# Five shared-expert batches ahead of the routed experts, instead of one

## The chip, the cores and the metric

The kernel runs on one core of a Trainium2 chip. The metric is the device time of one launch in microseconds (us). The kernel before took 819.09 us, the median of three runs (813.84 to 821.7).

## The reference

The input has 16 batches of 512 tokens with 128 features. An attention-like mixing layer (a scan over the tokens) and a feed-forward layer are each followed by a layer norm and a residual. The feed-forward layer has eight routed experts, two for each token, and eight small shared experts, which are computed together as one of width 512.

```python
x = x + layernorm(attn(layernorm(x)))
flat = layernorm(x).reshape(-1, 128)
top_v, top_i = top_k(softmax(flat @ gate_W.T), 2)
routed = sum over the 2 chosen experts of  gate * ((silu(flat @ w1_e) * (flat @ w3_e)) @ w2_e)
shared = ((silu(flat @ w1_s) * (flat @ w3_s)) @ w2_s) / 8
x = x + layernorm(0.5 * shared + 0.5 * routed)
```

## The kernel before

Stage one runs the 16 batches through a software pipeline: layer norm, mixing scan, second layer norm, routing, and a scatter of every token's row, by GpSimd's indirect DMAs, to the region of its two experts in HBM. In the same steps the expert weights w1 and w3 are split into a high and a low part, so that a full-precision product is three fast matmuls; both parts stay in SBUF until all are split, and are then written to HBM as an image. Stage two goes through 71 slots of 256 rows: it loads the rows and the expert's weights, multiplies up and down, and scatters the results to ys_rows. Stage three does the shared experts batch by batch (four chunks of up and down products, left in PSUM), adds the two routed results y2 of each token, normalizes and stores. One shared batch, batch 0, runs between stages one and two while the last rows are scattered; stage three does the other fifteen, one in each step of a pipeline in which VectorE, ScalarE and GpSimd also combine an earlier batch.

Of the kernel before, what the change touches and what calls it, by code (L numbers as in the profile page):

```python
# [30 lines left out]
P = 128  # L31
# [35 lines left out]
def pipeline(eng, count, skew, step, turn=2, unroll=None, new_turn=lambda: None, tail=0, head=0):  # L67

    unroll = unroll or turn
    first, last = max(head, skew + skew % 2 + 2), count - tail - (count - tail) % 2
    last -= (last - first) % unroll
    for t in range(first):
        step(t, t % turn, t // turn)
    if last > first:
        with eng.Fori(0, (last - first) // unroll) as i:
            new_turn()
            for n in range(first, first + unroll):  # L80
                step(unroll * i + n, n % turn, unroll // turn * i + n // turn)
        new_turn()
    for t in range(last, count + skew):
        step(t, t % turn, t // turn)
# [21 lines left out]
def build(nc, x_d, Wr_d, Wk_d, Wv_d, Wo_d, rmu_d, kmu_d, vmu_d, w_d, u_d,  # L106
# [10 lines left out]
    EARLY, EARLY_SPLIT = 1, 2  # L117
# [25 lines left out]
    with ExitStack() as ctx:  # L143
# [12 lines left out]
        w13h = sb("w13h", [P, E, 2, F], F32R)  # L156
        w13l = sb("w13l", [P, E, 2, F], F32R)
        stage = sb("stage", [P, 2, E // 2, F])

        flat_h, flat_l = (w[:, :, :, :].rearrange("p e n f -> p (e n f)") for w in (w13h, w13l))  # L160
        wbuf = [flat[:, n * WROW:(n + 1) * WROW] for flat in (flat_h, flat_l) for n in range(WB // 2)]
# [107 lines left out]
        fxT = xfT  # L269
# [11 lines left out]
        split_out, wcol_ready, w_in = sem("split_out"), sem("wcol_ready"), [sem(f"w_in{n}") for n in range(WB)]  # L281
# [25 lines left out]
        ysum_ready = sem("ysum_ready")  # L307
        down_done, shared_used = sem("down_done"), sem("shared_used")
# [10 lines left out]
        ps_xT, ps_xfT, ps_r, ps_k, ps_attn, ps_small = (bank[n] for n in (0, 1, 2, 3, 6, 7))  # L319
        ps_v = (bank[4], bank[5])  # L320
# [7 lines left out]
        ps_fg, ps_fu, ps_sh = bank[0:2], bank[2:4], bank[5:7]  # L328
# [6 lines left out]
        def weight(n):  # L335

            half = E // 2
            raw_w = stage[:, n // half % 2, n % half, :]
            if n >= 2 * E:
                return sh_h[:, n - 2 * E, :], sh_l[:, n - 2 * E, :], raw_w  # L340
            return w13h[:, n % E, n // E, :], w13l[:, n % E, n // E, :], raw_w
# [13 lines left out]
        def _(sp):  # L355
# [30 lines left out]
            def image_w13():  # L386
                sp.wait_ge(hi_ready, 2 * E)
                sp.wait_ge(lo_ready, 2 * E)
                for n, flat in enumerate((flat_h, flat_l)):
                    sp.dma_start(wimg_d[:, 2 * F * n:2 * F * (n + 1)].rearrange("(e p) f -> p e f", p=P),  # L390
                                 flat.bitcast(F32).rearrange("p (e f) -> p e f", e=E)).then_inc(split_out, 16)

            def load_f(n, par):

                sp.dma_start(fxT[:, par, :], xfT_d[n * P:(n + 1) * P, :] if isinstance(n, int)
                             else xfT_d[bass.ds(n * P, P), :]).then_inc(f_in[par], 16)

            def load_early(n):
                sp.wait_ge(xfT_out[n], NB // 2 * 16)
                sp.wait_ge(logits_psum, NB - 1 + n)  # L400
                load_f(n, n)

            def mix(t, par, half):
                if isinstance(t, int) and t == MIX_END:
                    load_early(0)
                if t in (6, 8, 10):
                    load_w13(t // 2 - 1)

                c = t - 5
                if within(c, NB):  # L410
                    sp.wait_ge(xfT_ready, c + 1)
                    sp.dma_start(xfT_d[c * P:(c + 1) * P, :] if isinstance(c, int) else xfT_d[bass.ds(c * P, P), :],
                                 xfT[:, 1 - par, :]).then_inc(xfT_out[1 - par], 16)
                if isinstance(t, int) and t == 6:
                    image_w2()
                if t == 12:
                    image_w13()
            pipeline(sp, NB, 5, mix, head=NB)
            for n in range(1, EARLY_SPLIT):
                load_early(n)  # L420
# [8 lines left out]

            sp.wait_ge(table_ready, 1)  # L430
# [17 lines left out]
            def carry(n, par, half):  # L448
# [4 lines left out]
                if within(b, NB):  # L453
                    wait(sp, shared_used, b - 1)
# [7 lines left out]
                if within(n + 2, NB):  # L462
                    sp.wait_ge(fxT_ready, n + 1)
                    load_f(n + 2, par)

            pipeline(sp, NB - 2, 6, carry)
# [4 lines left out]
        def _(pool):  # L471
# [95 lines left out]
            pool.wait_ge(split_out, 32)  # L567
# [40 lines left out]
        def _(act):  # L608
# [20 lines left out]
            def split_f(t, par, half):  # L629
                act.wait_ge(f_in[par], 16 * half + 16)  # L630
                wait(act, fgu_psum, C * (t - 1))
                s.activation(fxTh[:, par, :], fxT[:, par, :], ACT.Copy).then_inc(fxTh_ready, 1)
# [5 lines left out]

            def step(t, q4, _):
# [3 lines left out]
                if t == MIX_END:  # L643
                    split_f(0, 0, 0)
# [43 lines left out]
                for n in splits(t):  # L688
                    if n % (E // 2) == 0:
                        act.wait_ge(w13_in[n // (E // 2)], 32 if n == 2 * E else 16)  # L690
                        act.sem_inc(act_passed, 1)
                    hi, _, raw_w = weight(n)
                    s.activation(hi, raw_w, ACT.Copy).then_inc(hi_ready, 1)
                if within(b, NB):
# [5 lines left out]
                    last.then_inc(an_ready, 1)  # L700

# [3 lines left out]
            act.wait_ge(y_ready, NB)  # L705
            act.wait_ge(v_psum, NB)


            for c in range(C):
                silu(0, c)  # L710
            for b in range(EARLY, EARLY_SPLIT):
                split_f(b, b, 0)
# [31 lines left out]
            def shared(t, par, half):  # L744
                m, r = t - 1, t - 3

                has_m = within(m, NB) and not early(m, EARLY)
# [14 lines left out]
                if has_m:  # L762
                    silu(m, 1)
                last = part(range(J // 2, J))
# [4 lines left out]
                if within(t, NB) and not early(t, EARLY_SPLIT):  # L769
                    split_f(t, par, half)  # L770
# [3 lines left out]
            pipeline(act, NB, 3, shared)  # L774

        @block.tensor
        def _(pe):
# [23 lines left out]
            def shared_down(b, q, c):  # L801
                pe.wait_ge(fh_ready, C * b + (c + 1))
                if c == 0:
                    wait(pe, shared_used, b - 1)
# [3 lines left out]
                last.then_inc(down_done, 1)  # L808

            def step(t, q4, _):  # L810
# [36 lines left out]
                if isinstance(t, int) and t == MIX_END:  # L847
                    pe.wait_ge(lo_ready, 2 * E + 2)
                    pe.wait_ge(exps_ready, NB)
                    pe.wait_ge(fxT_ready, 1)  # L850
                    shared_up(0, 0, 0)
# [20 lines left out]
            pe.wait_ge(an_ready, NB)  # L872
            pe.wait_ge(w2s_ready, 1)
            for c in range(1, C):
                shared_up(0, 0, c)
                shared_down(0, 0, c - 1)
            shared_down(0, 0, C - 1)


# [44 lines left out]
            def shared(m, par, half):  # L924
                has_m = within(m, NB) and not early(m, EARLY)
                if has_m:
                    pe.wait_ge(fxT_ready, m + 1)
                    shared_up(m, par, 0)
                if within(m - 1, NB) and not early(m - 1, EARLY):
                    shared_down(m - 1, 1 - par, C - 1)  # L930
                if has_m:
                    for c in range(1, C):
                        shared_up(m, par, c)
                        shared_down(m, par, c - 1)

            pipeline(pe, NB, 1, shared)

        @block.vector
        def _(dve):
# [48 lines left out]
            def split_f(t, par):  # L988
# [4 lines left out]
            def hidden(m, c):  # L993
                dve.wait_ge(fsilu, C * m + (c + 1))
                wait(dve, down_done, C * m + (c - 1))
                v.tensor_tensor(fh[:, c % 2, :], ps_fu[c % 2][:, :], fsg[:, c % 2, :], ALU.mult).then_inc(fh_ready, 1)  # L996

            def step(t, q4, _):
# [176 lines left out]
                if isinstance(t, int) and t == MIX_END:  # L1175
                    dve.wait_ge(w2s_in, 16)
                    v.tensor_scalar(w2s[:, :, :], w2s[:, :, :], 0.5 / NS, None, ALU.mult).then_inc(w2s_ready, 1)
                    split_f(0, 0)


                for has, *parts in (
                        (has_b, m_vb), (has_r, residual), (has_b, m_aprev), (has_r, (third_stats, 0), (third_stats, 1),
                        (third_stats, 2), (third_stats, 3)), (has_b, m_ekcnt), (has_r, third_aggr),
                        (has_b, m_cnt, m_wkv, m_y), (has_c, r_max, r_diff), (has_m, m_bprev),
# [24 lines left out]
            assert EARLY == 1 and C == 4  # L1209
            hidden(0, 0)  # L1210
# [11 lines left out]
            hidden(0, 1)  # L1222
# [4 lines left out]
            hidden(0, 2)  # L1227
# [12 lines left out]
            hidden(0, 3)  # L1240
            for b in range(EARLY, EARLY_SPLIT):
                split_f(b, b)
# [40 lines left out]
            def combine(t, par, half):  # L1283
                m, b, r = t - 1, t - 2, t - 3
                acc_own = Own(dve, own["acc"], J + 2, b)
                has_b = within(b, NB)
                def shared(c):
                    if within(m, NB) and not early(m, EARLY):
                        hidden(m, c)


                def sums():
                    dve.wait_ge(down_done, C * (b + 1))
# [3 lines left out]
                                                ps_sh[par].rearrange("p (j d) -> p j d", d=D), ALU.add))  # L1297
# [8 lines left out]
                woven = has_b and not early(b, EARLY)  # L1306
                shared(0)
                shared(1)
                if woven:
                    sums()  # L1310
                shared(2)
                if woven:
                    last_stats()
                if within(t, NB) and not early(t, EARLY_SPLIT):
                    split_f(t, par)
# [6 lines left out]
                if has_b and not woven:  # L1322
                    sums()
                    last_stats()
                if has_b:
# [8 lines left out]
                    v.tensor_scalar(veps2[:, :], mv2[:, :, 1], EPS, None, ALU.add).then_inc(shared_used, 1)  # L1334
                    v.tensor_scalar(nmean2[:, :], mv2[:, :, 0], -1.0, None, ALU.mult).then_inc(fstats, 1)  # L1335

            pipeline(dve, NB, 3, combine)
# [27 lines left out]
```

## Time and profile before

| what | value |
|---|---|
| median of three runs | 819.09 us |
| profiled execution: time, span | 817.34 us, 815.4 us |
| TensorE matmul busy over the span | 675.7 us (83%) |
| TensorE busy from 280 to 290 us, granted clock from 290 to 300 us | 0 us, 0.58 |
| TensorE busy from 660 to 800 us | 138.59 us |
| TensorE busy from 800 us on | 0.03 us |
| share of TensorE in the chain that ended last | 51% |

The span is the time from the first to the last instruction of one profiled execution. Granted clock is the share of TensorE's full speed (1.0 is 2.4 GHz). Until about 280 us the kernel is in stage one, from 290 to about 660 us in stage two, then in stage three.

### The profile page before, as it was taken

How to read it: one execution, taken by the hardware profiler on the slowest of the kernel's cores; microseconds unless marked ns; L12 is line 12 of the kernel's file. 1: busy time of each engine (PE TensorE's matmuls, PEld its weight loads, DVE VectorE, ACT ScalarE, POOL GpSimd, SP SyncE). 2: the span in 40 equal slices, each digit the busy share in tenths (PEclk: the TensorE clock that was granted, in tenths of full speed). 3: DMA queues.
4: the chain of work that ended last, by engine and by line, in shares of the span. 5: the costliest groups of instructions: out<-in, count | busy, mean ns of one | idle time of the engine just before them, and what ended most of it. 6: DMA issues, size and time to landing. Idle time of an engine off the chain costs nothing.

```text
span 815.4 us, 16099 instructions
## 1 busy us (share of the span) xinstructions
PE 675.7 (83%) x4587; PEld 577.4 (71%) x4587; DVE 483.2 (59%) x1683; ACT 370.2 (45%) x954; POOL 454.4 (56%) x483
## 2 busy tenths in 40 slices
PE   5686556678655559999899899999899989999992
PEld 2343323344334459999899899999899978888881
DVE  5999697897885524444444444444444435666663
ACT  4664546666533214444344344444344425544452
POOL 3247878878887715666555556666565542222321
PEclk9998778988875759999999999999999999999997
DMA  9124412293112382224886862122712123334331
GB/s 272 50 97 144 155 36 79 85 383 127 56 67 81 119 290 61 53 58 146 282 299 237 303 238 56 52 56 75 275 54 54 45 79 112 121 103 115 108 108 42
DMA packets 82237, 105.54 MB, mean 129 GB/s; under 512 B 16247, under 2 KB 66187, under 8 KB 78746
## 3 DMA queue, kind: packets, MB, share of 16 engines
q1 hardware_dynamic: 63040, 51.58, 20.7%
q0 software_dynamic: 19136, 53.56, 19.1%
q8 instruction: 12, 0.20, 0.1%
q14 instruction: 23, 0.19, 0.1%
q10 hardware_dynamic: 26, 0.01, 0.0%
HBM read 126.78 MB, written 38.99 MB: 203 GB/s over the span
## 4 chain that ended last, share of the span: by engine, by line
PE 51%; POOL 17%; issue 11%; DVE 9%; DMA 9%; ACT 2%; SPq 0%; POOLq 0%; ACTq 0%; DVEq 0%
PE bank L892 13%; POOL xs_rows L532 11%; PE bank L789 10%; PE bank L790 10%; PE bank L791 9%; PE bank L806 6%; DMA w13h<-expert_weights,wcol 5%; POOL rstd L513 3%; DMA w13l<-expert_weights,wcol 2%; PE bank L909 2%; POOL rstd L548 1%; POOL ys_rows L583 1%; DVE st L951 1%; PE bank L815 1%; PE bank L816 1%
## 5 line engine op out<-in xcount | busy, mean ns | idle before, releaser
L583 POOL DMA_INDIRECT ys_rows<-raw,yrow x142 | 141.5, 997 | 133.4 <-ACT raw L733 106.6
L532 POOL DMA_INDIRECT xs_rows<-xf,idx x128 | 136.7, 1068 | 41.4 <-issue 37.9
L717 ACT ACTIVATE xT<-bank 128x512 f32<-128x512 f32 x142 | 85.1, 599 | 76.4 <-PE bank L791 72.1
L733 ACT ACTIVATE raw<-bank,ygate 128x128 f32<-128x128 f32 x142 | 44.4, 364 | 114.4 <-PE bank L892 114.4
L1248 DVE TENSOR_TENSOR th<-bank,xT 128x512 f32<-128x512 f32 x72 | 49.8, 692 | 78.3 <-PE bank L791 78.0
L1248 DVE TENSOR_TENSOR ekcnt<-bank,xT 128x512 f32<-128x512 f32 x70 | 48.4, 691 | 78.7 <-PE bank L791 78.4
L789 PE MATMUL bank<-xsTh,w13h 128*128 128x256 f32 x288 | 86.4, 300 | 9.2 <-DMA w13h<-expert_weights,wcol 8.1
L513 POOL TENSOR_TENSOR rstd<-veps,mhalf 128x4 f32<-128x4 f32 (+2 forms) x39 | 48.5, 1243 | 73.4 <-DVE nmean L1335 54.2
L789 PE MATMUL bank<-xsTh,w13l 128*128 128x256 f32 x280 | 82.4, 294 | 2.9 <-DMA w13l<-expert_weights,wcol 2.7
L790 PE MATMUL bank<-xsTl,w13h 128*128 128x256 f32 x288 | 82.7, 287 | 0.0
L791 PE MATMUL bank<-xsTh,w13h 128*128 128x256 f32 x288 | 82.6, 287 | 0.0
L790 PE MATMUL bank<-xsTl,w13l 128*128 128x256 f32 x280 | 79.0, 282 | 0.0
L791 PE MATMUL bank<-xsTh,w13l 128*128 128x256 f32 x280 | 78.7, 281 | 0.0
L996 DVE TENSOR_TENSOR enk<-bank,ek 128x512 f32<-128x512 f32 x64 | 44.3, 692 | 56.3 <-ACT ek L637 49.3
L806 PEld LDWEIGHTS bank<-w2s,enk 128*128 128x128 f32 x512 | 67.1, 193 | 12.2 <-DVE enk L996 7.2
L815 PE MATMUL bank<-xT,mix_w 128*128 128x512 f32 x96 | 60.7, 718 | 16.0 <-ACT xT L687 16.0
L806 PE MATMUL bank<-w2s,enk 128*128 128x128 f32 x512 | 68.9, 278 | 4.2 <-DVE enk L996 4.0
L637 ACT ACTIVATE ek<-bank 128x512 f32<-128x512 f32 x64 | 37.9, 592 | 61.2 <-PE bank L791 58.6
L789 PEld LDWEIGHTS bank<-xsTh,w13h 128*128 128x128 f32 x288 | 55.8, 194 | 11.0 <-issue 8.4
L816 PE MATMUL bank<-xT,mix_w 128*128 128x512 f32 x96 | 58.7, 699 | 0.0
L789 PE MATMUL bank<-fxTh,sh_l 128*128 128x512 f32 x128 | 56.7, 443 | 0.9 <-issue 0.9
L791 PEld LDWEIGHTS bank<-xsTh,w13h 128*128 128x128 f32 x288 | 56.2, 195 | 0.0
(173 smaller groups left out, 1660.0 us busy)
## 6 DMA issues: line engine op xcount, KB each, us to landing
xf<-xs_rows SPq DMA_DIRECT2D x71, 132.0 KB, 2.2
stage<-ys_rows SPq DMA_DIRECT2D x16, 512.0 KB, 4.3
x_all<-in_L_attn_x_dram SPq DMA_DIRECT2D x16, 256.0 KB, 5.2
stage<-in_L_ffn_w_e_dram SPq DMA_DIRECT2D x4, 1024.0 KB, 8.5
xfT_batches<-xfT SPq DMA_DIRECT2D x16, 256.0 KB, 2.0
expert_weights<-w13h SPq DMA_DIRECT2D x1, 4096.0 KB, 14.6
expert_weights<-w13l SPq DMA_DIRECT2D x1, 4096.0 KB, 26.8
xfT<-xfT_batches SPq DMA_DIRECT2D x16, 256.0 KB, 2.6
```

The source lines that it names most:

```text
L513: me.did(g.tensor_tensor(rs, ve, mhalf[:, 0:width], ALU.pow))
L532: pool.indirect_dma_start(xs_d[:, :], bass.IndirectOffsetOnAxis(ap=idx[:, q, k * J + j:k * J + j + 1], axis=0), xf[:, q, j, :], None).then ...
L583: pool.indirect_dma_start(ys_d[:, :], bass.IndirectOffsetOnAxis(ap=yrow[:, at, j:j + 1], axis=0), ys[:, at % 2, j * D:(j + 1) * D], None, ...
L717: s.activation(sg[n], ps_g[n][:, :], ACT.Silu).then_inc(silu_ready, 1)
L789: p.matmul(dst, ll, rh, start=True, stop=False)
L790: p.matmul(dst, lh, rl, start=False, stop=False)
L791: return p.matmul(dst, lh, rh, start=False, stop=True)
L806: last = p.matmul(ps_sh[q][:, j * P:(j + 1) * P], fh[:, c % 2, j * P:(j + 1) * P], w2s[:, c, :], start=(c == 0 and j == 0), stop=(c == C - ...
L815: p.matmul(dst[:, :], mix_w[:, n, 0, :], xT[:, par, 2:T + 2], start=True, stop=False)
L816: return p.matmul(dst[:, :], mix_w[:, n, 1, :], xT[:, par, 1:T + 1], start=False, stop=True)
L892: last = p.matmul(ps_y[par][:, j * D:(j + 1) * D], hT[par][:, c, j * P:(j + 1) * P], wbuf[at][:, 4 * F + c * D:4 * F + (c + 1) * D].bitcas ...
L1248: v.tensor_tensor(hT[par][:, n * C // 2:(n + 1) * C // 2, :].rearrange("p c s -> p (c s)"), ps_u[n][:, :], sg[n], ALU.mult).then_inc(h_rea ...
```

## The change

Batches 0 to 4 of the shared experts are computed from the last steps of stage one on, and finished ahead of stage two; the first chunks are woven into steps 18 to 20 of the pipeline. A new function `keep` copies each shared result from PSUM to SBUF (ring of seven), and the combination reads it there. In stage three step t now does shared batch t + 4 instead of t - 1, and still combines batch t - 2. The split weights sit in a ring of two groups, half the SBUF of before, and are written out in four groups at steps 6, 8, 10 and 12 instead of all at step 12; the split of groups 2 and 3 waits until the group that it overwrites has been written. PSUM banks are renumbered.

```diff
-    EARLY, EARLY_SPLIT = 1, 2
+    EARLY, KEPT = 5, 7
...
-        w13h = sb("w13h", [P, E, 2, F], F32R)
-        w13l = sb("w13l", [P, E, 2, F], F32R)
+        wb = sb("wb", [P, WB, WROW], F32R)
...
+        fxT = sb("fxT", [P, 2, T])
+        shs = sb("shs", [P, KEPT, T])
...
-                if t == 12:
-                    image_w13()
+                if t in (6, 8, 10, 12):
+                    image_w13(t // 2 - 3)
...
+            def keep(b):
+
+                act.wait_ge(down_done, C * (b + 1))
+                wait(act, combined, b - KEPT + 1)
+                s.activation(shs[:, b % KEPT, :], ps_sh[b % 2][:, :], ACT.Copy).then_inc(saved, 1)
...
+                        if E <= n < 2 * E:
+                            act.wait_ge(split_out[n // (E // 2) % 2], 32)
...
+                if t > NB + 1:
+                    if t == NB + 2:
+                        act.wait_ge(y_ready, NB)
+                        act.wait_ge(v_psum, NB)
+                    for i in range(2 * (t - NB - 2), 2 * (t - NB - 1)):
+                        early_silu(i)
...
+                if t == NB + 2:
...
+                    for i in range(2):
+                        up_of(i)
+                if t > NB + 2:
...
+                    for i in range(2 * (t - NB - 3), 2 * (t - NB - 2)):
+                        down_of(i)
+                        up_of(i + 2)
...
-            for c in range(1, C):
-                shared_up(0, 0, c)
-                shared_down(0, 0, c - 1)
-            shared_down(0, 0, C - 1)
-
+            for i in range(4, C * EARLY):
+                down_of(i)
+                if i + 2 < C * EARLY:
+                    up_of(i + 2)
+            pe.wait_ge(saved, EARLY)
...
             def combine(t, par, half):
-                m, b, r = t - 1, t - 2, t - 3
+                m, b, r = t - 1 + EARLY, t - 2, t - 3
...
-                    dve.wait_ge(down_done, C * (b + 1))
+                    dve.wait_ge(saved, b + 1)
                     dve.wait_ge(ysum_ready, b + 1)
                     wait(dve, fn_ready, b - 1)
                     acc_own.did(v.tensor_tensor(acc2[:, par, :, :], y2[:, par, :, 0:D],
-                                                ps_sh[par].rearrange("p (j d) -> p j d", d=D), ALU.add))
+                                                shs[:, b % KEPT, :].rearrange("p (j d) -> p j d", d=D), ALU.add))
```

## Rows read from the trace of the kernel before

**Rows 1.** Timeline of TensorE where stage two starts (start us, us, what, [idle before]).

```profile
290.73 0.69 PE L909 MATMUL bank<-ident,xf 128*128 128x128 f32 x2 [11.19 <-DMA xf<-xs_rows]
...
302.81 3.13 PE L892 MATMUL bank<-w13h,th 128*128 128x128 f32 x16
```

**Rows 2.** Timeline of all engines from 786 us on, the end of stage three.

```profile
788.12 1.05 PE L806 MATMUL bank<-w2s,enk 128*128 128x128 f32 x8
...
790.76 0.37 SPq L456 DMA_DIRECT2D stage<-ys_rows  x1
...
795.26 1.28 POOL L599 TENSOR_TENSOR stage<-stage 128x512 f32<-128x512 f32 x1 [2.89 <-DMA stage<-ys_rows]
...
797.30 1.05 PE L806 MATMUL bank<-w2s,enk 128*128 128x128 f32 x8
...
799.74 0.17 DVE L1334 TENSOR_SCALAR veps<-mv 128x4 f32<-128x4 f32 x1
...
804.29 0.17 DVE L1334 TENSOR_SCALAR veps<-mv 128x4 f32<-128x4 f32 x1
```

More of the change, by code:

```diff
@@ L73, in pipeline @@
     first, last = max(head, skew + skew % 2 + 2), count - tail - (count - tail) % 2
-    last -= (last - first) % unroll
+    last = max(first, last - (last - first) % unroll)
     for t in range(first):
@@ L153, in build, with ring_part @@
         bank = [ctx.enter_context(nc.psum_tensor(f"bank{n}", [P, 512], F32)) for n in range(8)]
-        w13h = sb("w13h", [P, E, 2, F], F32R)
-        w13l = sb("w13l", [P, E, 2, F], F32R)
+        wb = sb("wb", [P, WB, WROW], F32R)
         stage = sb("stage", [P, 2, E // 2, F])
-        flat_h, flat_l = (w[:, :, :, :].rearrange("p e n f -> p (e n f)") for w in (w13h, w13l))
-        wbuf = [flat[:, n * WROW:(n + 1) * WROW] for flat in (flat_h, flat_l) for n in range(WB // 2)]
+        ring, wbuf = wb[:, :, :].rearrange("p a n -> p (a n)"), [wb[:, n, :] for n in range(WB)]
+        HALVES = E // 2 * F
+        def ring_part(group, low):
+            start = (group % 2 * 2 + low) * HALVES
+            return ring[:, start:start + HALVES]
         sh_h = sb("sh_h", [P, 2, F], F32R)
@@ L266, in build @@
         ygate = sb("ygate", [P, 4, H])
-        fxT = xfT
+        fxT = sb("fxT", [P, 2, T])
+        shs = sb("shs", [P, KEPT, T])
         fxTh = sb("fxTh", [P, 2, T], F32R)
@@ L280, in build @@
         w_small, w2s_in, w2_out = sem("w_small"), sem("w2s_in"), sem("w2_out")
-        split_out, wcol_ready, w_in = sem("split_out"), sem("wcol_ready"), [sem(f"w_in{n}") for n in range(WB)]
+        split_out, wcol_ready, w_in = sem2("split_out"), sem("wcol_ready"), [sem(f"w_in{n}") for n in range(WB)]
         turned, setup_act, setup_dve = sem("turned"), sem("setup_act"), sem("setup_dve")
@@ L306, in build @@
         fgu_psum, fsilu, fh_ready = sem("fgu_psum"), sem("fsilu"), sem("fh_ready")
-        ysum_ready = sem("ysum_ready")
-        down_done, shared_used = sem("down_done"), sem("shared_used")
+        ysum_ready, saved, combined = sem("ysum_ready"), sem("saved"), sem("combined")
+        down_done = sem("down_done")
         fstats, frstd, fn_ready, res_ready = sem("fstats"), sem("frstd"), sem("fn_ready"), sem("res_ready")
@@ L316, in build @@
         block = ctx.enter_context(nc.Block())
-        ps_xT, ps_xfT, ps_r, ps_k, ps_attn, ps_small = (bank[n] for n in (0, 1, 2, 3, 6, 7))
-        ps_v = (bank[4], bank[5])
+        ps_xT, ps_xfT, ps_r, ps_k, ps_attn, ps_small = (bank[n] for n in (0, 5, 2, 3, 6, 7))
+        ps_v = (bank[1], bank[4])
         ps_logits = ps_small[:, 0:J * E]
@@ L326, in build @@
         ps_g, ps_u = bank[1:3], bank[3:5]
-        ps_fg, ps_fu, ps_sh = bank[0:2], bank[2:4], bank[5:7]
+        ps_fg, ps_fu, ps_sh = bank[0:2], bank[2:4], (bank[4], bank[6])
         def xcols(b):
@@ L340, in weight @@
                 return sh_h[:, n - 2 * E, :], sh_l[:, n - 2 * E, :], raw_w
-            return w13h[:, n % E, n // E, :], w13l[:, n % E, n // E, :], raw_w
+            hi, lo = (ring_part(n // half, low)[:, n % half * F:(n % half + 1) * F] for low in range(2))
+            return hi, lo, raw_w
         def first_groups(t):
@@ L384, in image_w2, with image_w13, load_f @@
                                  w2_d[e].rearrange("(c p) d -> p c d", p=P)).then_inc(w2_out, 16)
[L386 to L401, printed above, removed]
+            def image_w13(group):
+                sp.wait_ge(hi_ready, E // 2 * (group + 1))
+                sp.wait_ge(lo_ready, E // 2 * (group + 1))
+                rows = slice(group % 2 * (E // 2) * P, (group % 2 + 1) * (E // 2) * P)
+                for low in range(2):
+                    cols = slice((2 * low + group // 2) * F, (2 * low + group // 2 + 1) * F)
+                    sp.dma_start(wimg_d[rows, cols].rearrange("(e p) f -> p e f", p=P),
+                                 ring_part(group, low).bitcast(F32).rearrange("p (e f) -> p e f", f=F))\
+                      .then_inc(split_out[group % 2], 16)
+            def load_f(n):
+                sp.wait_ge(xfT_out[n % 2], 16 * (n // 2 + 1))
+                wait(sp, fxT_ready, n - 1)
+                sp.dma_start(fxT[:, n % 2, :], xfT_d[n * P:(n + 1) * P, :]).then_inc(f_in[n % 2], 16)
             def mix(t, par, half):
-                if isinstance(t, int) and t == MIX_END:
-                    load_early(0)
+                if t in (17, 18):
+                    load_f(t - 17)
                 if t in (6, 8, 10):
@@ L415, in mix @@
                     image_w2()
-                if t == 12:
-                    image_w13()
+                if t in (6, 8, 10, 12):
+                    image_w13(t // 2 - 3)
             pipeline(sp, NB, 5, mix, head=NB)
-            for n in range(1, EARLY_SPLIT):
-                load_early(n)
             sp.wait_ge(pads_ready, 1)
@@ L427, in _ @@
                              zrow[:, :].rearrange("p (a d) -> p a d", a=1).to_broadcast([P, H, XW])).then_inc(padded, 16)
+            for n in range(2, EARLY + 2):
+                load_f(n)
             sp.wait_ge(table_ready, 1)
@@ L453, in carry @@
                 if within(b, NB):
-                    wait(sp, shared_used, b - 1)
+                    wait(sp, combined, b - 1)
                     src = ys_t[b] if isinstance(b, int) else ys_t[bass.ds(b, 1)].rearrange("a p j d -> p (a j) d")
@@ L461, in carry @@
                     sp.dma_start(dst, res[:, par, :].rearrange("p (j d) -> p j d", d=D)).then_inc(out_done[par], 16)
[L462 to L466, printed above, removed]
+                if within(n + EARLY + 2, NB):
+                    load_f(n + EARLY + 2)
+            pipeline(sp, NB - 2, 6, carry, head=NB - 2)
             for q in range(2):
@@ L565, in fetch @@
                                         bounds_check=E * P - 1, oob_is_err=False).then_inc(w_in[at], 16)
-            pool.wait_ge(split_out, 32)
+            for n in range(2):
+                pool.wait_ge(split_out[n], 64)
             pool.wait_ge(w2_out, E * 16)
@@ L627, in norm, with split_f @@
                 return last
-            def split_f(t, par, half):
-                act.wait_ge(f_in[par], 16 * half + 16)
+            def split_f(t):
+                par = t % 2
+                act.wait_ge(f_in[par], 16 * (t // 2) + 16)
                 wait(act, fgu_psum, C * (t - 1))
@@ L637, in silu, with early_silu @@
                 s.activation(fsg[:, c % 2, :], ps_fg[c % 2][:, :], ACT.Silu).then_inc(fsilu, 1)
+            def keep(b):
+                act.wait_ge(down_done, C * (b + 1))
+                wait(act, combined, b - KEPT + 1)
+                s.activation(shs[:, b % KEPT, :], ps_sh[b % 2][:, :], ACT.Copy).then_inc(saved, 1)
+            def early_silu(i):
+                silu(i // C, i % C)
+                if i >= C and i % C == 1:
+                    keep(i // C - 1)
+                if i % C == 0 and i >= C or i == 1:
+                    split_f((i + C - 1) // C + (i > 1))
             def step(t, q4, _):
@@ L642, in step @@
                 q = 1 - par
-                if t == MIX_END:
-                    split_f(0, 0, 0)
                 if within(a, NB):
@@ L700, in step @@
                     last.then_inc(an_ready, 1)
-            pipeline(act, NB, 5, step, turn=4, head=NB)
[L705 to L712, printed above, removed]
+                if t == NB + 1:
+                    split_f(0)
+                if t > NB + 1:
[4 more added lines that the diff above has]
+                        early_silu(i)
+            pipeline(act, NB, 5, step, turn=4, head=NB)
+            for i in range(6, C * EARLY):
+                early_silu(i)
+            keep(EARLY - 1)
+            split_f(EARLY + 1)
             def silu_slot(m, n):
@@ L744, in shared @@
             def shared(t, par, half):
-                m, r = t - 1, t - 3
-                has_m = within(m, NB) and not early(m, EARLY)
+                m, r = t - 1 + EARLY, t - 3
+                has_m = m >= EARLY and within(m, NB)
                 def part(js):
@@ L763, in shared @@
                     silu(m, 1)
+                if within(m - 1, NB) and m > EARLY:
+                    keep(m - 1)
                 last = part(range(J // 2, J))
@@ L768, in shared @@
                     silu(m, 2)
-                if within(t, NB) and not early(t, EARLY_SPLIT):
-                    split_f(t, par, half)
+                if EARLY + 2 <= m + 1 < NB:
+                    split_f(m + 1)
                 if has_m:
                     silu(m, 3)
-            pipeline(act, NB, 3, shared)
+            pipeline(act, NB, 3, shared, head=NB)
         @block.tensor
@@ L803, in shared_down @@
                 if c == 0:
-                    wait(pe, shared_used, b - 1)
+                    wait(pe, saved, b - 1)
                 for j in range(J):
@@ L808, in shared_down, with up_of, down_of @@
                 last.then_inc(down_done, 1)
+            def up_of(i):
+                b, n = i // C, i % C
+                if n == 0:
+                    pe.wait_ge(fxT_ready, b + 1)
+                shared_up(b, b % 2, n)
+            def down_of(i):
+                shared_down(i // C, i // C % 2, i % C)
             def step(t, q4, _):
@@ L846, in step @@
                     last.then_inc(attn_psum, 1)
-                if isinstance(t, int) and t == MIX_END:
+                if t == NB + 2:
                     pe.wait_ge(lo_ready, 2 * E + 2)
                     pe.wait_ge(exps_ready, NB)
-                    pe.wait_ge(fxT_ready, 1)
-                    shared_up(0, 0, 0)
+                    pe.wait_ge(xT_ready, NB)
+                    for i in range(2):
+                        up_of(i)
+                if t > NB + 2:
+                    if t == NB + 3:
+                        pe.wait_ge(w2s_ready, 1)
+                        pe.wait_ge(an_ready, NB)
+                    for i in range(2 * (t - NB - 3), 2 * (t - NB - 2)):
+                        down_of(i)
+                        up_of(i + 2)
                 if within(a, NB):
@@ L869, in _ @@
             pipeline(pe, NB, 5, step, turn=4, head=NB)
-            pe.wait_ge(an_ready, NB)
-            pe.wait_ge(w2s_ready, 1)
-            for c in range(1, C):
-                shared_up(0, 0, c)
-                shared_down(0, 0, c - 1)
-            shared_down(0, 0, C - 1)
+            for i in range(4, C * EARLY):
[3 more added lines that the diff above has]
+            pe.wait_ge(saved, EARLY)
             def up(at, par, n, chunks):
@@ L922, in _, with shared @@
             pe.wait_ge(ys_ready, SLOTS)
[L924 to L936, printed above, removed]
+            def shared(t, par, half):
+                m = t + EARLY
+                if within(m, NB):
+                    up_of(C * m)
+                if within(m - 1, NB) and m > EARLY:
+                    down_of(C * m - 1)
+                if within(m, NB):
+                    for i in range(C * m + 1, C * (m + 1)):
+                        up_of(i)
+                        down_of(i - 1)
+            pipeline(pe, NB - EARLY, 1, shared, head=NB - EARLY)
         @block.vector
@@ L985, in over, with split_f @@
                 return small.rearrange("p (j a) -> p j a", a=1).to_broadcast([P, J, E])
-            def split_f(t, par):
+            def split_f(t):
+                par = t % 2
                 dve.wait_ge(fxTh_ready, t + 1)
@@ L996, in hidden, with early_hidden @@
                 v.tensor_tensor(fh[:, c % 2, :], ps_fu[c % 2][:, :], fsg[:, c % 2, :], ALU.mult).then_inc(fh_ready, 1)
+            def early_hidden(i):
+                hidden(i // C, i % C)
+                if i % C == 1:
+                    split_f(i // C + 1)
             def step(t, q4, _):
@@ L1173, in run @@
                             part() if callable(part) else part[0](*part[1:])
-                if isinstance(t, int) and t == MIX_END:
+                if t == NB + 1:
                     dve.wait_ge(w2s_in, 16)
                     v.tensor_scalar(w2s[:, :, :], w2s[:, :, :], 0.5 / NS, None, ALU.mult).then_inc(w2s_ready, 1)
-                    split_f(0, 0)
+                if t == NB + 2:
+                    split_f(0)
                 for has, *parts in (
@@ L1183, in step @@
                         (third_stats, 2), (third_stats, 3)), (has_b, m_ekcnt), (has_r, third_aggr),
+                        (t > NB + 2, (early_hidden, 2 * (t - NB - 3)), (early_hidden, 2 * (t - NB - 3) + 1)),
                         (has_b, m_cnt, m_wkv, m_y), (has_c, r_max, r_diff), (has_m, m_bprev),
@@ L1206, in _ @@
             v.tensor_copy(nextrow_i[:, :], nextrow[:, :]).then_inc(pads_ready, 1)
-            assert EARLY == 1 and C == 4
-            hidden(0, 0)
+            early_hidden(4)
+            early_hidden(5)
             do(v.tensor_tensor(tcount[:, :], nextrow[:, :], region0[:, :], ALU.subtract))
@@ L1221, in _ @@
                                tend[:, :].rearrange("p (e a) -> p e a", a=1).to_broadcast([P, E, SLOTS]), ALU.is_ge))
-            hidden(0, 1)
+            early_hidden(6)
             dc.did(v.tensor_reduce(slot_n[:, :], past[:, :, :].rearrange("p e n -> p n e"), AX_X, ALU.add))
@@ L1226, in _ @@
                                tjump[:, :].rearrange("p (e a) -> p e a", a=1).to_broadcast([P, E, SLOTS]), ALU.mult))
-            hidden(0, 2)
+            early_hidden(7)
             dc.did(v.tensor_reduce(slot_r[:, :], past[:, :, :].rearrange("p e n -> p n e"), AX_X, ALU.add))
@@ L1239, in _ @@
                                    op0=ALU.mult, op1=ALU.add).then_inc(table_ready, 1)
-            hidden(0, 3)
-            for b in range(EARLY, EARLY_SPLIT):
-                split_f(b, b)
+            for i in range(8, C * EARLY):
+                early_hidden(i)
+            split_f(EARLY + 1)
             def hidden_slot(m, par, n):
@@ L1287, in shared @@
                 def shared(c):
-                    if within(m, NB) and not early(m, EARLY):
+                    if m >= EARLY and within(m, NB):
                         hidden(m, c)
                 def sums():
-                    dve.wait_ge(down_done, C * (b + 1))
+                    dve.wait_ge(saved, b + 1)
                     dve.wait_ge(ysum_ready, b + 1)
@@ L1303, in last_stats @@
                         acc_own.did(v.bn_stats(st2[:, j, :], acc2[:, par, j, :]))
-                woven = has_b and not early(b, EARLY)
                 shared(0)
                 shared(1)
-                if woven:
+                if has_b:
                     sums()
                 shared(2)
-                if woven:
+                if has_b:
                     last_stats()
-                if within(t, NB) and not early(t, EARLY_SPLIT):
-                    split_f(t, par)
+                if EARLY + 2 <= m + 1 < NB:
+                    split_f(m + 1)
                 shared(3)
@@ L1321, in combine @@
                      .then_inc(res_ready, 1)
-                if has_b and not woven:
-                    sums()
-                    last_stats()
                 if has_b:
@@ L1333, in combine @@
                     wait(dve, fn_ready, b)
-                    v.tensor_scalar(veps2[:, :], mv2[:, :, 1], EPS, None, ALU.add).then_inc(shared_used, 1)
+                    v.tensor_scalar(veps2[:, :], mv2[:, :, 1], EPS, None, ALU.add).then_inc(combined, 1)
                     v.tensor_scalar(nmean2[:, :], mv2[:, :, 0], -1.0, None, ALU.mult).then_inc(fstats, 1)
-            pipeline(dve, NB, 3, combine)
+            pipeline(dve, NB, 3, combine, head=NB)
 _INS = ['L0_attn_x', 'L0_attn_Wr', 'L0_attn_Wk', 'L0_attn_Wv', 'L0_attn_Wo', 'L0_attn_r_mu', 'L0_attn_k_mu',
```

## The prediction

> Stage three is bound by TensorE: the same down product of two batches in a row stands at 788.12 and 797.30 us, so a shared batch costs 9.18 us there [rows 2]. The change takes four of them out of that stage: 4 × 9.18 = 36.7 us less.
>
> Two things give most of it back. First, the combination keeps its place: step t combines batch t - 2, as before. The shared products now end at step 11 instead of step 16, so five more steps have nothing but the combination in them. Such a step is a chain through VectorE, GpSimd and ScalarE: 4.55 us from one veps to the next, at 799.74 and 804.29 us [rows 2]. There the routed results were already in SBUF. In a row of such steps the load of y2 also joins the chain: it is issued at 790.76 and its sum starts at 795.26 us [rows 2], 4.5 us, and GpSimd does that sum ahead of the rstd of the batch before. I take 5.3 us a step, 5 × 5.3 = 26.5 us. Stage three then gains about 10 us.
>
> Second, the four batches need 4 × 9.18 = 37 us of TensorE ahead of stage two, where it was idle for only 11.19 us, and reached its first down product at 302.81 us [rows 1], after a slow start. Two chunks in each of three woven steps hide some. The rest should end near 305 us, and the slots then start without waiting for weights: I expect stage two's rhythm 5 to 8 us late.
>
> The sum is 819 - 10 + 6 = 815 us. The earlier writing of the weights I price at nothing.
>
> The strongest way to the other side: the woven chunks hold up the last routing steps and the ring makes a split wait for its write, stage two starts 18 us late, and the time is about 828 us.
>
> I predict 815 us, 8 times in 10 within 799 to 831 us; faster by over 1% 0.34, within 1% 0.45, slower by over 1% 0.21.

## The result and the profile after

The changed kernel took 836.49 us, the median of four runs (833.27 to 841.84), against 819.28 us for the kernel before (also four runs): 1.0241 times as long, 95% interval 1.0195 to 1.0287. It is about 17 us slower. The profiled execution, 841.84 us with a span of 840.0 us, is the longest of the four, so the medians are used for times, and the profiled executions for stretches.

The first rows are TensorE's timeline of the changed kernel where stage two starts. L833 is the shared down product, L951 the transposes of a slot's rows, L934 a slot's down product.

```profile
273.32 1.16 PE L833 MATMUL bank<-w2s,enk 128*128 128x128 f32 x8 [1.85 <-DVE enk L1038]
...
288.06 2.08 PE L833 MATMUL bank<-w2s,enk 128*128 128x128 f32 x8 [11.19 <-DVE enk L1038]
292.11 1.05 PE L833 MATMUL bank<-w2s,enk 128*128 128x128 f32 x8
...
321.53 1.16 PE L833 MATMUL bank<-w2s,enk 128*128 128x128 f32 x8 [0.52 <-DVE enk L1038]
323.37 0.44 PE L951 MATMUL bank<-ident,xf 128*128 128x128 f32 x2 [0.69 <-ACT shs L651]
...
331.37 1.95 PE L934 MATMUL bank<-wb,th 128*128 128x128 f32 x16
...
336.21 1.95 PE L934 MATMUL bank<-wb,ekcnt 128*128 128x128 f32 x16
```

In the kernel before, the second slot's down product (L892 there) stood here:

```profile
308.83 1.95 PE L892 MATMUL bank<-w13h,ekcnt 128*128 128x128 f32 x16
```

The first slot's down product moved from 302.81 to 331.37 us, the second one's from 308.83 to 336.21 us. An idle stretch like the one that the change was to fill is still there: 11.19 us before the slots, now 11.19 us (by chance the same figure) in the middle of the early shared products. The windows of the changed kernel show the clock around it (us, then busy time and count of each engine, granted clock, DMA share, GB/s):

```profile
270.00:280.00 10.00, 5.03 (x28) 3.45 (x26) 1.65 (x8) 0.00 (x0) 7.60 (x8) 0.73 0.38 116
280.00:290.00 10.00, 1.94 (x9) 1.94 (x10) 2.54 (x8) 2.09 (x4) 4.79 (x5) 0.50 0.53 146
290.00:300.00 10.00, 9.97 (x56) 8.34 (x56) 7.96 (x16) 3.31 (x6) 1.06 (x1) 0.92 0.18 39
```

TensorE was at the lower of its two clock levels (0.50) when it came back: the eight matmuls at 288.06 us took 2.08 us, those at 292.11 us 1.05 us. It had fallen there before the wait: the up products took 0.62 to 0.63 us each from 274.55 us on, and 0.40 us until 270.87 us.

The wait names VectorE's product `enk`, but that is only the last link. The timelines of SyncE and ScalarE in the same stretch of the changed kernel show what held it:

```profile
273.70 8.95 SPq L431 DMA_DIRECT2D xs_rows<-zrow  x8
282.75 6.25 SPq L408 DMA_DIRECT2D fxT<-xfT_batches  x3
```

```profile
269.00 0.60 ACT L645 ACTIVATE ek<-bank 128x512 f32<-128x512 f32 x1 [0.41 <-PE bank L818]
286.17 0.63 ACT L640 ACTIVATE fxTh<-fxT 128x512 fp32r<-128x512 f32 x1 [16.58 <-DMA fxT<-xfT_batches]
286.71 0.58 ACT L645 ACTIVATE ek<-bank 128x512 f32<-128x512 f32 x1
```

SyncE issues the rows of shared batch 2 (L408) only after eight padding writes (L431), each behind a row number that it reads from SBUF. They take it from 273.70 to 282.75 us. ScalarE's program has the split of batch 2 (L640) ahead of the silu (L645) of batch 1's second chunk, so it sat idle for 16.58 us, and a chunk whose up products had ended at 271.3 us waited until 286.71 us, for rows of another batch.

The last rows are the timeline of the changed kernel at the end of stage three. L606 is GpSimd's sum of the two routed results, veps the VectorE instruction that ends a batch's statistics.

```profile
783.43 1.05 PE L833 MATMUL bank<-w2s,enk 128*128 128x128 f32 x8
...
792.62 1.05 PE L833 MATMUL bank<-w2s,enk 128*128 128x128 f32 x8
...
801.20 0.36 SPq L463 DMA_DIRECT2D stage<-ys_rows  x1
...
805.62 1.26 POOL L606 TENSOR_TENSOR stage<-stage 128x512 f32<-128x512 f32 x1 [2.44 <-DMA stage<-ys_rows]
805.91 1.00 DVE L1380 TENSOR_SCALAR veps<-mv 128x4 f32<-128x4 f32 x1
...
806.94 0.36 SPq L463 DMA_DIRECT2D stage<-ys_rows  x1
...
811.65 1.08 DVE L1380 TENSOR_SCALAR veps<-mv 128x4 f32<-128x4 f32 x1
```

A shared batch still costs 9.19 us (783.43 to 792.62). A bare combination step, one without a shared batch in it, takes 5.74 us from one veps to the next (805.91 to 811.65).

Three cuts of the span, the down products of the second and the last slot, give the balance (us, from the timelines; the last three kernels are the experiments below):

| kernel | second slot's down | last slot's down | end | slots | stage three |
|---|---|---|---|---|---|
| before | 308.83 | 656.59 | 815.4 | 347.8 | 158.8 |
| changed | 336.21 | 690.00 | 840.0 | 353.8 | 150.0 |
| changed, rows asked for earlier | 321.48 | 670.03 | 820.2 | 348.6 | 150.2 |
| the same, two early batches | 312.33 | 663.75 | 824.1 | 351.4 | 160.4 |
| changed, four buffers for y2 | 338.47 | 685.04 | 830.6 | 346.6 | 145.6 |

The change costs 27.4 us ahead of the slots and brings 8.8 us behind them: 18.6 us, near the 17.2 us between the medians. The slots do the same work in all five. The 6 us that they took longer in the changed kernel do not come with the change: the kernel with four buffers for y2, which is the same up to stage three, went through them in 346.6 us, 1.2 us less than the kernel before. Part of the spread is the wait for weights (11.5 us in the changed kernel, 9.2 us with four buffers, 8.5 us before).

### The profile page after: what moved, and what is told of

Its sections match the earlier page's. It is cut to its first block, busy times and chain, and to the rows that moved or that the text cites. A ratio compares the mean times of both kernels' runs of the same rounds, so it can differ in the third digit from the quotient of the medians.

```text
span 840.0 us, 15858 instructions
## 1 busy us (share of the span) xinstructions
PE 675.2 (80%) x4587; PEld 578.6 (69%) x4587; DVE 487.7 (58%) x1683; ACT 382.6 (46%) x974; POOL 456.1 (54%) x483
## 3 DMA queue, kind: packets, MB, share of 16 engines
q0 software_dynamic: 19136, 53.56, 18.8%
## 4 chain that ended last, share of the span: by engine, by line
PE 53%; POOL 16%; issue 10%; DVE 8%; DMA 7%; ACT 4%; SPq 1%; POOLq 0%; ACTq 0%; DVEq 0%
PE bank L934 13%; PE bank L816 10%; PE bank L817 10%; PE bank L818 10%; POOL xs_rows L538 10%; PE bank L833 7%; DMA wb<-expert_weights,wcol 6%; POOL rstd L519 3%; PE bank L951 2%; POOL rstd L554 1%; ACT xT L777 1%; DVE st L992 1%; POOL ys_rows L590 1%; PE bank L851 1%; POOL nbias L521 1%
## 5 line engine op out<-in xcount | busy, mean ns | idle before, releaser
L816 PE MATMUL bank<-xsTh,wb 128*128 128x256 f32 x568 | 168.1, 296 | 13.1 <-DMA wb<-expert_weights,wcol 11.5
L817 PE MATMUL bank<-xsTl,wb 128*128 128x256 f32 x568 | 161.3, 284 | 0.0
L818 PE MATMUL bank<-xsTh,wb 128*128 128x256 f32 x568 | 161.2, 284 | 0.0
L816 PEld LDWEIGHTS bank<-xsTh,wb 128*128 128x128 f32 x568 | 108.5, 191 | 15.9 <-issue 15.9
L818 PEld LDWEIGHTS bank<-xsTh,wb 128*128 128x128 f32 x568 | 108.7, 191 | 0.0
L817 PEld LDWEIGHTS bank<-xsTl,wb 128*128 128x128 f32 x568 | 108.5, 191 | 0.0
L569 POOL DMA_INDIRECT wb<-expert_weights,wcol x71 | 74.0, 1042 | 48.9 <-issue 48.6
L833 PEld LDWEIGHTS bank<-w2s,enk 128*128 128x128 f32 x512 | 68.1, 195 | 21.3 <-DVE enk L1038 16.3
L833 PE MATMUL bank<-w2s,enk 128*128 128x128 f32 x512 | 70.0, 281 | 14.2 <-DVE enk L1038 14.1
L851 PE MATMUL bank<-xT,mix_w 128*128 128x512 f32 x96 | 60.3, 714 | 15.4 <-ACT xT L707 15.4
L934 PE MATMUL bank<-wb,th 128*128 128x128 f32 x576 | 70.5, 276 | 0.9 <-DVE th L1298 0.9
L934 PE MATMUL bank<-wb,ekcnt 128*128 128x128 f32 x560 | 70.4, 280 | 0.0
L934 PEld LDWEIGHTS bank<-wb,th 128*128 128x128 f32 x576 | 67.5, 193 | 1.1 <-issue 1.1
L934 PEld LDWEIGHTS bank<-wb,ekcnt 128*128 128x128 f32 x560 | 67.7, 198 | 0.0
```

Of the source, the lines that this page charges most:

```text
L569: pool.indirect_dma_start(wbuf[at].bitcast(F32), None, wimg_d[:, :], bass.IndirectOffsetOnAxis(ap=wcol[:, at:at + 1], axis=0), bounds_chec ...
L816: p.matmul(dst, ll, rh, start=True, stop=False)
L817: p.matmul(dst, lh, rl, start=False, stop=False)
L818: return p.matmul(dst, lh, rh, start=False, stop=True)
L833: last = p.matmul(ps_sh[q][:, j * P:(j + 1) * P], fh[:, c % 2, j * P:(j + 1) * P], w2s[:, c, :], start=(c == 0 and j == 0), stop=(c == C - ...
L851: p.matmul(dst[:, :], mix_w[:, n, 0, :], xT[:, par, 2:T + 2], start=True, stop=False)
```

## Experiments

**Rows asked for earlier.** SyncE asks for the rows of shared batches 2 and 3 ahead of the padding writes.

```diff
+            for n in range(2, 4):
+                load_f(n)
             sp.wait_ge(pads_ready, 1)
...
-            for n in range(2, EARLY + 2):
+            for n in range(4, EARLY + 2):
                 load_f(n)
```

> The rows of shared batches 2 and 3 are asked for ahead of the eight padding writes on SyncE's queue, instead of behind them; nothing else differs from the changed kernel. Theory A (the late rows are the main cause of the loss): TensorE's 11.2 us wait ahead of its sixth shared down product goes away, and with it the slow products after it; the first slot's down product moves from 331.4 to about 318 us, and the time falls by about 13 us, from 836.5 to about 823. Rival B (the 37 us of products put ahead of the slots are the loss, whatever the order of loads): the wait turns into another wait of about the same length, on rows, results or weights, and the time stays within 3 us of 836.5.

It took 822.07 us (median of ten runs) beside 817.65 us for the kernel before on the same chip: 1.0068, interval 1.0027 to 1.0108. TensorE's timeline of this kernel:

```profile
273.92 1.16 PE L835 MATMUL bank<-w2s,enk 128*128 128x128 f32 x8 [1.87 <-DVE enk L1040]
276.33 1.05 PE L835 MATMUL bank<-w2s,enk 128*128 128x128 f32 x8
...
308.34 1.16 PE L835 MATMUL bank<-w2s,enk 128*128 128x128 f32 x8 [0.52 <-DVE enk L1040]
310.19 0.44 PE L953 MATMUL bank<-ident,xf 128*128 128x128 f32 x2 [0.69 <-ACT shs L653]
...
316.64 1.95 PE L936 MATMUL bank<-wb,th 128*128 128x128 f32 x16
...
321.48 1.95 PE L936 MATMUL bank<-wb,ekcnt 128*128 128x128 f32 x16
```

The sixth shared down product follows the fifth after 2.41 us instead of 14.74 us, and the first slot's down product comes 14.7 us earlier. The granted clock stayed at 1.00 from 274 to 300 us. Theory A holds: the late rows are most of the loss. Rival B falls as the main cause; 4.4 us remain between the medians.

**Two early batches.** The same kernel, with `EARLY, KEPT = 2, 7` for `5, 7`.

> As the run before, with the rows of batches 2 and 3 asked for early, but two shared batches ahead of the slots instead of five. Theory A1 (an early batch costs its 9.18 us of TensorE as soon as the idle time before the slots is used up, and stage three gives back only 9.18 - 5.75 = 3.4 us for it, since its step remains as a bare combination): three fewer early batches take about 19 us off the start of the slots, which then begin near 291 us as before the change, and add 10 us to stage three; the time is about 817, some 6 us under the kernel with five. Rival B1 (an early batch is a gain, and only the late rows spoiled it): two early batches give up three times 3.4 us or more, and the time is 10 us or more above the kernel with five.

It took 824.42 us (1.0059 times the kernel before, interval 1.0029 to 1.0089), within 0.3% of the kernel with five early batches. Neither expectation was met. Its timeline of TensorE at the start of the slots:

```profile
279.83 1.16 PE L835 MATMUL bank<-w2s,enk 128*128 128x128 f32 x8 [1.03 <-DVE enk L1040]
293.58 0.66 PE L953 MATMUL bank<-ident,xf 128*128 128x128 f32 x2 [12.60 <-DMA xf<-xs_rows]
...
303.14 0.58 PE L818 MATMUL bank<-xsTh,wb 128*128 128x256 f32 x1 [3.10 <-DMA wb<-expert_weights,wcol]
...
306.29 3.14 PE L936 MATMUL bank<-wb,th 128*128 128x128 f32 x16
```

With two batches TensorE is idle for 12.60 us again, and the slots start slowly: 12.7 us from the transposes to the first down product, against 6.5 us with five. Of the 6.2 us between these, 3.10 us are a wait for weights. The granted clock was 0.57 from 290 to 300 us and 0.66 from 300 to 310 us; with five batches it was 1.00 from 310 to 317 us, where the slots start there. Three more early batches are 27.5 us of TensorE, but move the second slot's down product by only 9.2 us (312.33 to 321.48); the idle time and the slow start, 18.8 us together, are near the 18.3 us that this leaves. Stage three gives back 10.2 us for them, as expected. The first theory had left out that the early products also replace the slow start; with two and with five early batches the time is about the same.

**Four buffers for y2.** The changed kernel, late rows and all, with four buffers in the place of two (GpSimd and VectorE index them by `t % 4` and `b % 4`, and GpSimd's loop over the batches is unrolled for it).

```diff
-                    wait(sp, combined, b - 1)
+                    wait(sp, combined, b - 3)
...
-                    sp.dma_start(y2[:, 1 - par, :, :], src).then_inc(y2_in[1 - par], 16)
+                    sp.dma_start(y2[:, b % 4, :, :], src).then_inc(y2_in[b % 4], 16)
...
-            pipeline(pool, NB, 1, last_norm)
+            pipeline(pool, NB, 1, last_norm, head=NB)
```

> The changed kernel with the late rows as they are, but four buffers for y2 in place of two, so that its load is no longer tied to the combination two batches before. Theory A2 (in the bare steps at the end the load and sum of y2 are on the chain): a bare step falls from 5.75 us, the distance of two veps in the changed kernel, to about 4.55 us as in the last step of the kernel before; five or six such steps give 6 to 7 us, so about 830 us. Rival B2 (the bare step is the chain of statistics, rstd, normalization and residual alone, or the traffic of the two transfers): the step stays over 5.4 us and the time within 2 us of 836.5.

It took 833.59 us (median of four runs), 2.9 us less than the changed kernel; the intervals of the two ratios to the kernel before (1.0139 to 1.0242 here, 1.0195 to 1.0287 there) overlap, so the time alone does not decide. The timeline does:

```profile
800.21 0.17 DVE L1381 TENSOR_SCALAR veps<-mv 128x4 f32<-128x4 f32 x1
...
800.62 1.29 POOL L520 TENSOR_TENSOR rstd<-veps,mhalf 128x4 f32<-128x4 f32 x1 [1.93 <-DVE nmean L1382]
...
802.24 1.26 POOL L607 TENSOR_TENSOR stage<-stage 128x512 f32<-128x512 f32 x1
802.33 1.65 ACT L778 ACTIVATE xT<-ekcnt,nbias,rstd 128x128 f32<-128x128 f32 x4 [3.17 <-POOL nbias L522]
...
805.02 0.17 DVE L1381 TENSOR_SCALAR veps<-mv 128x4 f32<-128x4 f32 x1
```

The bare step fell to 4.81 us, and stage three, from the last slot's down product at 685.04 us to the end at 830.6 us, from 150.0 to 145.6 us. Theory A2 holds for the step, though not down to 4.55 us. Six steps, from the first veps after the shared products to the last, took 33.85 us in the changed kernel (795.06 to 828.91) and take 29.36 us here (790.10 to 819.46): 4.5 us, a minor part of the whole.

## Why the prediction was wrong

The forecast was 815 us, a small gain, with 799 to 831 us as its range; the kernel took 836.49 us.

- **Main cause of the outcome: the rows of the third early batch, batch 2, came late.** SyncE issued their load behind eight padding writes that took it from 273.70 to 282.75 us. ScalarE, which does its work in program order, held back a silu whose inputs were ready at 271.3 us, and TensorE stood idle for 11.19 us and then worked at a granted clock of 0.50. With nothing but the loads of batches 2 and 3 moved ahead of the padding, the kernel took 822.07 us in the place of 836.49 us: about 14 of the 17 us (1.0068 times the kernel before, in the place of 1.0241).
- **The step that failed: that the added shared products would end near 305 us, and the slots run 5 to 8 us late.** They ended at 322.7 us, and the slots were 27.4 us late. I had added up TensorE's work and asked only whether the engine was free, and took the rows for ready. With 27 us in the place of the 6 us the forecast's own sum gives 819 - 10 + 27 = 836 us, so this one term carries the miss. The kernel before already showed the price: its eight padding writes kept SyncE for 8.93 us, where nothing waited behind them.
- **The same term was also too small without the late rows.** With the loads moved, the products end at 309.5 us, 4.5 us after the forecast's 305 us, and the slots are 12.7 us late (308.83 to 321.48 us).
- **Stage three was right.** Four shared batches less and five bare combination steps more were forecast as a gain of 10 us; it measured 8.8 us. A bare step was taken as 5.3 us and measured 5.74 us. The load of the two routed results was in that chain, as forecast: with four buffers for them in the place of two the step took 4.81 us.
- **Why there is no gain even with the rows in time.** 12.7 us lost ahead of the slots against 8.6 us won in stage three make 4.1 us; the measured loss was 4.4 us. The pipeline of stage three keeps its place for the combination, so a shared batch taken out leaves a step behind that costs 5.74 of its 9.18 us. The new order of steps even adds one: with two early batches in place of one, stage three got longer, 160.4 against 158.8 us. A pipeline that combines earlier was not tried.
- **The forecast's bad case (828 us) was right in one of its two causes, by a way that it did not name.** It had the shared chunks that are woven into the last steps of stage one hold up the last routing, and the ring of weights hold up a split. The last routing indices came at 272.39 us instead of 267.55 us, and the last scatter at 285.08 us instead of 282.56 us. TensorE was busy with shared products long after that scatter, but the padding writes need the end of the routing: they began at 273.70 us instead of 268.81 us, and the late rows stood behind them. So the weaving has a part in the lateness, about 4.9 us; no run took it away alone. A cost of the ring is not visible: with its writes long done, the statistics of the last batch but one came at 243.55 us instead of 242.61 us, and the other three kernels with the ring had them at 242.27 to 245.65 us.

Weaving silu between exponentials also brought five loads of ScalarE's function table between 253 and 269 us, in place of one in that stretch before. What they cost in time no run separated:

```profile
262.25 1.28 ACT L645 ACT_TABLE_LOAD   x1
263.54 1.14 ACT L645 ACTIVATE ek<-bank 128x512 f32<-128x512 f32 x2
264.86 0.60 ACT L675 ACTIVATE xfT<-bank 128x512 f32<-128x512 f32 x1 [0.17 <-PE bank L862]
265.47 1.28 ACT L684 ACT_TABLE_LOAD   x1
```

These rows of ScalarE's timeline in the changed kernel show 1.28 us for a load, with the next function 0.01 us behind it. The Trainium skill, "ScalarE: Activation LUTs", section "What ACT_TABLE_LOAD costs", gives about 1.28 us for the load and 1.38 us more for a drain. The first figure agrees; no drain shows in these rows, where the second load also starts 0.01 us after the function before it ended (264.86 and 0.60 us, then 265.47).

## What to carry to other kernels

When work is moved into another engine's idle time, follow its inputs as well as the engine: which queue issues their load, what stands ahead of it there, and which in-order engine will stop for it with ready work behind. Before taking work out of a stage that runs as a pipeline, count the steps that remain with only the other part in them; here such a step kept 5.74 of 9.18 us. An idle stretch can be worth more than its length when a slow start follows it (here 6.2 us behind 12.60 us of idle time), and that part is gained only once.

## What the runs showed of the hardware

A tiny VectorE instruction was held by GpSimd. In five of the six bare steps of the changed kernel veps, the variances with a small constant added (128x4), took 0.82 to 1.08 us instead of 0.17 us, and ended when GpSimd's sum of the two routed results (y2) ended: the sum at 805.62 us took 1.26 us, to 806.88, and veps ended at 806.91 us. The load of y2 for a later batch is issued behind that veps, so the step becomes one loop: 4.42 us from the issue to the sum, 1.26 us of the sum, 0.06 us to the next issue, 5.74 us in all. With four buffers the sum ran beside ScalarE's normalization, and veps was back at 0.17 us; what the earlier load and what the end of this hold brought was not separated. The Trainium skill, "SBUF — State Buffer", section "Who interferes with whom", says that VectorE and GpSimd share a pair of ports that one holds for a whole instruction while the other is blocked, and that tensor_scalar can be one of those that need it. The trace agrees with that: veps, a tensor_scalar, ended 0.02 to 0.03 us after the sum.

GpSimd's rstd (one over the standard deviation) also became longer. It runs beside VectorE's addition of the shared result, which read that from PSUM before the change and reads it from SBUF after it. First the kernel before, then the changed kernel:

```profile
800.07 0.69 DVE L1296 TENSOR_TENSOR ekcnt<-stage,bank 128x512 f32<-128x512 f32 x1
800.16 1.02 POOL L513 TENSOR_TENSOR rstd<-veps,mhalf 128x4 f32<-128x4 f32 x1 [3.62 <-DVE nmean L1335]
```

```profile
806.98 0.69 DVE L1346 TENSOR_TENSOR ekcnt<-stage,shs 128x512 f32<-128x512 f32 x1
807.16 1.38 POOL L519 TENSOR_TENSOR rstd<-veps,mhalf 128x4 f32<-128x4 f32 x1 [0.28 <-DVE nmean L1381]
```

In the changed kernel's last step, with no addition beside it, rstd took 1.01 us again. With four buffers it took 1.29 us, 0.27 us more than before the change, and the step 4.81 us, 0.26 us more than the 4.55 us of the kernel before. That the place of the shared result is the reason is not shown: no run changed it alone.
